# Turning layer-0 state through 32x32 squares and HBM scratch instead of on TensorE, in a gated graph network on one Trainium2 core

## The diff under test

For groups 3 to 15 the layer-0 rows are no longer turned by TensorE. VectorE transposes each 32x32 square of `relu_nat` in its place, the result is written to an HBM scratch tensor (two, used in turn), and four reads bring the squares into `h` in turned order, one for each 32 partitions. ScalarE then casts `h` to `h_hi`, and GpSimd subtracts for `h_lo`. Statistics and mask are made five steps ahead, the normalised rows four steps ahead (three for group 3). The PSUM banks of the two later layers' turns are now one for each layer. Groups 0 to 2 stay on TensorE.

```diff
+    def by_transfer(n):
+
+        return order[n][0] == 0 and order[n][1] >= 3
...
+    SQ = 32
+    QUADS = P // SQ
+    bounce = [nc.dram_tensor(f"bounce{p}", (P, COLS), f32, kind="Internal").ap() for p in range(2)]
+    bounce_by_quadrant = [d.rearrange("(j b) (g i a) -> i b g j a", b=SQ, g=PER, a=SQ) for d in bounce]
...
+        relu_squares = [sb(f"relu_squares{p}", [P, COLS]) for p in range(2)]
...
+            return [Step(n, it) for n in range(max(s - 3, 0), min(s + 6, STEPS)) if slot_of(n) == s and time(n) == when
+                    and not (stage == "transpose" and by_transfer(n))]
+
+        def transpose_bank(st):
+
+            return ps_t[st.n % 2 if st.l == 0 else st.l - 1]
...
+        def first_steps(s, it, lead):
+
+
+            if s + lead == at[(0, 3)] + 1:
+                return [Step(s + lead - 1, it)]
             n = s + lead
-            return [Step(n, it)] if n < STEPS and order[n][0] == 0 and order[n][1] >= done else []
+            return [Step(n, it)] if n < STEPS and order[n][0] == 0 and order[n][1] >= 4 else []
...
+        def transferred(s, it):
+
+            return [Step(s + 1, it)] if s + 1 < STEPS and by_transfer(s + 1) else []
+
+        def transfers(st):
+
+            return st.pair - 1 + st.parity
...
+            def transfer(g, p, count):
+                sp.wait_ge(squares_made, g - 2)
+                sp.dma_start(bounce[p][:, :], relu_squares[p][:, :]).then_inc(bounce_written[p], 16)
+                sp.wait_ge(bounce_written[p], 16 * count)
+                for i in range(QUADS):
+                    sp.dma_start(h[0][p][i * SQ:(i + 1) * SQ, :].rearrange("b (g j a) -> b g j a", g=PER, a=SQ),
+                                 bounce_by_quadrant[p][i]).then_inc(h0_loaded[p], 16)
...
                 load_after(g, g % 2)
+            transfer(3, 1, 1)
             with sp.Fori(0, (GROUPS - 2 - STORES_BEHIND) // 2) as it:
                 for p in range(2):
                     load_after(2 * it + (STORES_BEHIND + p), p)
+                    transfer(2 * it + (STORES_BEHIND + p), p, it + (1 + p))
                     store(2 * it + p, p)
+            transfer(F - 1, 0, (F - 1) // 2 - 1)
+            transfer(F, 1, F // 2)
...
-                if st.l == 0:
+                if st.l == 0 and not by_transfer(st.n):
                     pool.wait_ge(h0_done, st.g + 1)
...
+            def transferred_lo(st):
+
+                pool.wait_ge(h_hi_done[0], st.g + 1)
+                pool.tensor_tensor(h_lo[0][st.parity][:, :], h[0][st.parity][:, :],
+                                   h_hi[0][st.parity][:, :].bitcast(f32), ALU.subtract).then_inc(h_lo_done[0], 1)
...
             def slot(s, it):
+                for st in transferred(s, it):
+                    transferred_lo(st)
...
-                for st in first_steps(s, it, 4, 3):
+                for st in first_steps(s, it, 5):
                     inverse_deviation(st)
...
-                    act.copy(h_hi[0][st.parity][:, :], ps_t[st.n % 2][:, :]).then_inc(h_hi_done[0], 1)
+                    act.copy(h_hi[0][st.parity][:, :], transpose_bank(st)[:, :]).then_inc(h_hi_done[0], 1)
...
-                    act.copy(nat[st.ring][:, :], ps_t[st.n % 2][:, :]).then_inc(nat_done[st.l], 1)
+                    act.copy(nat[st.ring][:, :], transpose_bank(st)[:, :]).then_inc(nat_done[st.l], 1)
...
+            def transferred_hi(st):
+                act.wait_ge(h0_loaded[st.parity], 16 * QUADS * transfers(st))
+                act.wait_ge(z_made[0], st.g - 1)
+                act.copy(h_hi[0][st.parity][:, :], h[0][st.parity][:, :]).then_inc(h_hi_done[0], 1)
...
             def slot(s, it):
+                for st in transferred(s, it):
+                    transferred_hi(st)
...
                     dve.wait_ge(aggregated[0], st.g - 1)
-                    dve.wait_ge(transposed[0], st.g - 1)
+                    if not st.in_loop and st.g0 - 2 < 3:
+                        dve.wait_ge(transposed[0], st.g - 1)
...
+            def square_rows(st):
+
+                dve.wait_ge(relu_done, st.g + 1)
+                if st.in_loop or st.g0 >= 5:
+                    dve.wait_ge(bounce_written[st.parity], 16 * (transfers(st) - 1))
+                dve.wait_ge(diff_done[0], st.g - 1)
+                dve.transpose(relu_squares[st.parity][:, :], relu_nat[st.parity][:, :]).then_inc(squares_made, 1)
...
-                for st in first_steps(s, it, 4, 3):
+                for st in first_steps(s, it, 5):
                     row_statistics(st)
                     mask(st)
                     aggregate_statistics(st)
-                for st in first_steps(s, it, 3, 3):
+                for st in first_steps(s, it, 4):
                     centre(st)
                     scale(st)
+                    square_rows(st)
                 for st in gates(s, it):
...
-                last = transposed_before(st)
-                if last and last.l == 0:
-                    pe.wait_ge(h_lo_done[0], last.g + 1)
-                elif last:
-                    pe.wait_ge(nat_done[last.l], last.g + 1)
-                transpose4(ps_t[st.n % 2], src).then_inc(transposed[st.l], 1)
+                if st.in_loop or (st.l and st.g0):
+                    pe.wait_ge(nat_done[st.l], st.g)
+                elif st.n >= 2:
+                    pe.wait_ge(h_lo_done[0], {0: 1, 1: 3, 2: 2}[st.l])
+                transpose4(transpose_bank(st), src).then_inc(transposed[st.l], 1)
```

More of the change, by code:

```diff
@@ L152, in gnn_residual_kernel @@
         rows_copied, late_out_ready = sem("rows_copied"), sem("late_out_ready")
+        squares_made = sem("squares_made")
+        bounce_written = [sem(f"bounce_written{p}") for p in range(2)]
+        h0_loaded = [sem(f"h0_loaded{p}") for p in range(2)]
         class Step:
@@ L181, in prepared @@
             slot_of = transpose_slot if stage == "transpose" else aggregate_slot
[L182 to L188, removed]
-            n = s + lead
-            return [Step(n, it)] if n < STEPS and order[n][0] == 0 and order[n][1] >= done else []
+            return [Step(n, it) for n in range(max(s - 3, 0), min(s + 6, STEPS)) if slot_of(n) == s and time(n) == when
[5 more added lines that the diff above has]
+                return [Step(s + lead - 1, it)]
+            n = s + lead
+            return [Step(n, it)] if n < STEPS and order[n][0] == 0 and order[n][1] >= 4 else []
[3 more added lines that the diff above has]
+            return st.pair - 1 + st.parity
         def run_slots(eng, slot):
@@ L573, in first_state_lo @@
                     dve.wait_ge(h0_done, st.g - 1)
-                dve.tensor_tensor(h_lo[0][st.parity][:, :], ps_t[st.n % 2][:, :], h_hi[0][st.parity][:, :].bitcast(f32),
+                dve.tensor_tensor(h_lo[0][st.parity][:, :], transpose_bank(st)[:, :], h_hi[0][st.parity][:, :].bitcast(f32),
                                   ALU.subtract).then_inc(h_lo_done[0], 1)
```

## The computation

```python
h = maximum(layernorm(x), 0)
for i in range(3):
    m = einsum('bnd,de->bne', h, weight[i])
    aggr = einsum('bst,bsd->btd', (adj != 0), m)
    gi, gh = aggr @ w_ih.T + b_ih, h @ w_hh.T + b_hh     # each in r, z, n parts
    r, z = sigmoid(i_r + h_r), sigmoid(i_z + h_z)
    n = tanh(i_n + r * h_n)
    h = (1 - z) * n + z * h
out = x + h
```

## Where the time went without the edit

| | us |
|---|---|
| time, median of 3 runs (lowest, highest) | 298.63 (298.36, 298.75) |
| span of the profiled execution | 296.4 |
| TensorE matmul, busy in the profiled execution | 284.1 (96%) |
| VectorE | 238.8 (81%) |
| GpSimd | 216.5 (73%) |
| ScalarE | 170.9 (58%) |

### Profiler output for the unedited kernel

The page is one execution under the profiler, slowest core; times in us unless marked ns, Lnnn a source line. Parts: engine busy times, 40 slices in busy tenths (PEclk is TensorE's granted clock), DMA queues, the critical chain, the costliest instruction groups (busy, mean ns, idle before and its releaser), DMA issues.

```text
span 296.4 us, 5207 instructions
## 1 busy us (share of the span) xinstructions
PE 284.1 (96%) x1541; PEld 238.1 (80%) x1541; DVE 238.8 (81%) x466; ACT 170.9 (58%) x292; POOL 216.5 (73%) x169
## 2 busy tenths in 40 slices
PE   7989899999999999999999999999999999999992
PEld 6767678887888888887888888888888878888881
DVE  3999759699797979889797988979799977355365
ACT  3664557654655654665565566566456656664761
POOL 2599588785796977869597877968687697774671
PEclk9999999999999999999999999999999999999998
DMA  8351002003120302112030201203010100100103
GB/s 218 79 169 42 0 1 73 0 3 106 35 74 0 106 3 64 42 35 71 0 106 0 88 18 35 71 0 106 0 35 1 37 0 0 38 0 1 38 0 106
DMA packets 27359, 13.37 MB, mean 45 GB/s; under 512 B 1616, under 2 KB 27344, under 8 KB 27344
## 3 DMA queue, kind: packets, MB, share of 16 engines
q1 hardware_dynamic: 26544, 12.79, 15.1%
q10 hardware_dynamic: 800, 0.39, 0.5%
HBM read 8.98 MB, written 4.19 MB: 44 GB/s over the span
## 4 chain that ended last, share of the span: by engine, by line
PE 78%; DVE 11%; issue 5%; POOL 2%; DMA 2%; ACT 1%; SPq 0%; DVEq 0%; POOLq 0%
PE ps_g L772 12%; PE ps_r L779 7%; PE ps_r L780 7%; PE ps_r L781 7%; PE ps_t L725 6%; PE ps_z L781 6%; PE ps_z L780 6%; PE ps_z L779 6%; PE ps_hn L779 4%; PE ps_in L779 3%; PE ps_in L780 3%; PE ps_in L781 3%; PE ps_hn L781 3%; PE ps_hn L780 3%; DVE relu_nat L557 3%
## 5 line engine op out<-in xcount | busy, mean ns | idle before, releaser
L322 POOL TENSOR_TENSOR zd<-h,n 128x512 f32<-128x512 f32 x46 | 60.5, 1315 | 33.2 <-ACT n L458 33.2
L458 ACT ACTIVATE n<-rh,bi 128x512 f32<-128x512 f32 x47 | 34.1, 725 | 77.4 <-DVE rh L594 77.4
L588 DVE SCALAR_TENSOR_TENSOR rh<-ps_hn,bh,r 128x512 f32<-128x512 f32 x48 | 35.8, 745 | 42.9 <-issue 38.8
L329 POOL TENSOR_TENSOR zd<-z,zd 128x512 f32<-128x512 f32 x47 | 63.0, 1339 | 5.9 <-ACT z L440 0.2
L335 POOL TENSOR_TENSOR h_lo<-h,h_hi 128x512 fp32r<-128x512 f32 x30 | 41.5, 1382 | 2.9 <-ACT h_hi L471 2.9
L312 POOL TENSOR_TENSOR h<-h_hi,h_lo 128x512 f32<-128x512 f32 x16 | 26.0, 1630 | 22.1 <-DVE h_lo L574 22.1
L434 ACT ACTIVATE r<-ps_r,b_rz 128x512 f32<-128x512 f32 x48 | 32.9, 685 | 15.2 <-PE ps_r L781 15.2
L772 PEld LDWEIGHTS ps_g<-mask_all,nat 128*128 128x128 f32 x256 | 33.5, 191 | 2.8
L594 DVE TENSOR_TENSOR rh<-ps_in,rh 128x512 f32<-128x512 f32 x47 | 32.1, 683 | 3.7 <-PE ps_in L781 3.1
L601 DVE TENSOR_TENSOR h<-n,zd 128x512 f32<-128x512 f32 x45 | 35.0, 778 | 0.0
L772 PE MATMUL ps_g<-mask_all,nat 128*128 128x128 f32 (+1 forms) x256 | 33.7, 274 | 0.0
(11 more groups left out here) (114 smaller groups left out, 673.1 us busy)
## 6 DMA issues: line engine op xcount, KB each, us to landing
x_all<-in_x_dram SPq DMA_DIRECT2D x16, 256.0 KB, 2.9
adj_raw<-in_adj_dram SPq DMA_DIRECT2D x16, 256.0 KB, 3.3
out_dram<-out_rows SPq DMA_DIRECT2D x15, 256.0 KB, 2.3
out_dram<-relu_nat SPq DMA_DIRECT2D x1, 256.0 KB, 2.3
whh_nat<-in_L_gnn_w_hh_dram ACTq DMA_DIRECT2D x1, 192.0 KB, 3.6
w_nat<-in_L_gnn_weight_dram SPq DMA_DIRECT2D x1, 192.0 KB, 4.0
wih_nat<-in_L_gnn_w_ih_dram ACTq DMA_DIRECT2D x1, 192.0 KB, 5.0
bi<-in_L_gnn_b_ih_dram SPq DMA_DIRECT2D x1, 1.5 KB, 4.9
```

The lines of the kernel that those rows point to most:

```text
L322: pool.tensor_tensor(zd[st.ring][:, :], state(st.l, st)[:, :], n_sb[st.ring][:, :], ALU.subtract) \
L329: pool.tensor_tensor(zd[st.ring][:, :], z_sb[st.ring][:, :], zd[st.ring][:, :], ALU.mult) \
L458: act.activation(n_sb[st.ring][:, :], rh[st.ring][:, :], ACT.Tanh, bias=bi[:, 2:3]).then_inc(n_done[st.l], 1)
L588: dve.scalar_tensor_tensor(out=rh[st.ring][:, :], in0=ps_hn[:, :], scalar=bh[:, 2:3], in1=r_sb[st.ring][:, :], op0=ALU.add, op1=ALU.mult). ...
```

## A guess before measuring

TensorE was taken to bound the kernel where the change acts. Turns removed, -5.7 us, plus VectorE waiting, 1.3, plus group 3, 0.4, gave -4.0 us: 294.6 us, range 291.8 to 299.5 us.

## On the chip

Change in run time: +1.6%.

The changed kernel takes 304.18 us (median of 6 runs, 302.76 to 304.39) against 298.71 us before in the same comparison: ratio 1.0164, 95% interval [1.0145, 1.0183]. It is slower by 5.5 us, where 294.6 us (291.8 to 299.5) had been forecast. The profiled execution took 302.76 us with a span of 300.5 us (before: 296.4 us). Executions of a kernel mostly fall into two groups by TensorE's granted clock, about 1.4 us apart (the changed kernel 302.8 to 303.0 us at 0.994 to 0.997 of full speed and 304.1 to 304.4 us at 0.988 to 0.991), so that of the 5.5 us the two profiled executions, both at 0.996 or more, show 4.1 us of span; two executions of 726 and 1,566 us in the experiments are left out of every number.

A forecast was written before the change was run, and what follows sets the result against it.

The forecast's parts named there:

- TensorE bounds the kernel where the change acts: Steady stretch of 200 us: TensorE is busy 198.65 us, VectorE 172.44; all time removed from TensorE lies on the path.
- Thirteen turns of 0.44 us are removed: On TensorE: thirteen turns of four squares, each 0.44 us of weight loads, go away, saving 5.7 us.
- VectorE's sum stays even: VectorE loses thirteen low parts of 0.68 us, gains thirteen turns of about 0.7; 0.1 us more waiting per group, 1.3 us.
- late hand-over: VectorE hands its product to TensorE late and eats the gain: top of the range, 299.5 us.
- Group 3 costs 0.4 us for its shorter lead: At group 3, whose lead is shorter, 0.4 us of waiting is allowed.
- The cast on ScalarE and the low part on GpSimd come off the path: ScalarE's cast and the low part, now on GpSimd, come a step sooner and not on the path.
- The transfer takes 8 to 11 us and stays hidden: Write of 256 KB, read in 2,048 pieces: 8 to 11 us, hidden as squares are ready about 12 us early.
- The strongest way to a slower kernel: VectorE's turn takes 1.2 us, not 0.7, or pieces land a microsecond late: about 0.7 us per group net, 303 us.

## Looking back

### Why the prediction was wrong

The main cause: the squares that the change puts on VectorE ahead of the reset product, and the shift of the normalising by one step, make VectorE hand that product over late, and TensorE waits longer than its removed turns took. Over the run TensorE's matmuls waited 1.7 us for that product in the kernel before and 8.5 us in the changed one, 6.8 us more, against 5.7 us of turns removed; the changed kernel takes 304.2 us, the kernel before 298.7 us. Adding the parts one at a time shows the cause. With three quarters of the layer-0 turns left out on TensorE and nothing else changed the kernel took 295.8 us; with the normalising moved one step ahead it took 299.4 us, with the squares on VectorE 302.9 us, with both 305.4 us, without any transfer. In these kernels VectorE still made the low part of the state as well, about 0.7 us for each group, so the sums are not the price of each part in the changed kernel; but in an early step where this makes no difference, the squares ahead of the product took the step from 7.27 to 7.99 us, by as much as they last (0.71 us).

- *TensorE bounds the kernel where the change acts, and its time comes off in full.* Right in the steady part: with 0.33 us of turns left out per group and nothing added, three steps went from 17.16 to 16.83 us. Over the whole kernel 2.9 of the 4.3 us left out came off.
- *Thirteen turns of 0.44 us are removed, 5.7 us.* Right as to TensorE's work: three steps in a row without waits take 17.02 us in the kernel before and 16.58 us in the changed one (both seen where no wait falls). But in the steady part the changed kernel took 17.36 us.
- *VectorE's sum stays even, so its waits grow by only 0.1 us a group, 1.3 us in all.* This is the step that failed. The sizes were right (the squares took 0.71 us, estimated 0.7; the low part that left VectorE took 0.68), and VectorE was busy for 169.7 of 200 us against 172.4 before. The place was wrong. The low part stood behind the reset product; the squares stand ahead of it, between the scaling and the product for which TensorE waits. TensorE's waits in three steps were 17.18 - 17.02 = 0.16 us before and 17.36 - 16.58 = 0.78 us after: 0.62 us more, six times the allowance, and more than the 0.44 us removed. The forecast named this late hand-over as what could eat the gain, at 299.5 us at most; it came to more.
- *Group 3 costs 0.4 us for its shorter lead.* Mis-sized, and for other reasons: by step 6 the changed kernel was 3.3 us behind, 3.0 of them in step 5 (9.04 us against 6.05), where TensorE waited 1.08 us for a new state and 1.61 us for the reset product. The transfer was in time there. GpSimd's low part of group 3 stood ahead of a difference and an update; put behind them for this group alone, it took 0.83 us off the step. The wait for the reset product stands behind group 4's normalising, which the shift moved there, and its squares: on top of the left-out turns the shift took the step from 6.36 to 7.63 us and the squares to 8.35 us.
- *The cast on ScalarE and the low part on GpSimd come off the path.* Wrong for the low part: at group 3 its place cost the 0.83 us just named. With the squares out of the way, at the end of VectorE's slot, the new state waited 0.78 us for GpSimd, whose difference and update stand behind that low part; the kernel took 303.4 us.
- *The transfer takes 8 to 11 us and stays hidden.* Hidden, right: in the steady part it landed 6.4 us before its use, and one of thirteen casts waited for it, 0.41 us. At about 7.5 us it was a little shorter than estimated.
- *The strongest way to a slower kernel: a VectorE turn of 1.2 us or late pieces, 303 us.* The time was near by luck: the turn took 0.71 us and the pieces were in time. The sum is loose as well: 0.7 us for each of thirteen groups on top of 294.6 us is 303.7 us, and on top of the time before 307.7 us.

Why did no change of order help? A loop tells it: VectorE's run, from the reset product before which it had stood to the end of the third one, and the rest of the loop until VectorE starts the next (means over six loops of three steps in the steady part, from the timelines):

| kernel | run | rest | sum |
|---|---|---|---|
| before | 13.57 | 3.61 | 17.18 |
| changed | 12.62 | 4.74 | 17.36 |
| changed, squares behind the product or last in the slot | 11.73 | 5.64 | 17.37 |
| changed, ScalarE's cast behind its gates | 14.08 | 3.30 | 17.38 |
| changed, squares last and low part earlier | 13.84 | 3.71 | 17.55 |

Taking the squares out made the run 0.9 us shorter and the rest as much longer, as the new state then waited for GpSimd. Taking GpSimd's low part or ScalarE's cast out of the rest put GpSimd's instructions beside VectorE's centring, and the run grew. The two engines exclude each other in these instructions: centring took 0.86 us while GpSimd stood, and 3.40 us beside two GpSimd instructions of 1.27 and 1.29 us, which with its own 0.86 us is the sum, 3.42 us, within 0.02 us; the new state took 0.68 or 1.73 us in the same way. The squares took 0.69 to 0.71 us whether GpSimd worked beside them or not. The Trainium skill (SBUF — State Buffer, section "SBUF: two separate sides") calls the port pair that VectorE and GpSimd share "an exclusive lock, not a bandwidth split": whichever starts first has it for its whole instruction, a GpSimd instruction or one of VectorE's that uses two ports or, against a GpSimd instruction that reads SBUF, has two inputs from SBUF. The trace agrees: centring and the new state, which has two inputs, grew by what GpSimd took, and the squares, with one input, did not.

Open is how much of the shift's 0.54 us in three steps (16.83 to 17.37) is a collision with GpSimd and how much ScalarE's order. The equal sums of 17.36 to 17.38 us in the changed kernel and its first three variants of order are measured, not explained beyond these trades. No run has the squares on VectorE without the low part and without the transfer.

### What to carry to other kernels

Work moved from a busy engine to one with idle time costs what the product behind it is late, not what the engine's busy share suggests: look up which instruction stands next in that engine's order, who waits for it, and how early it must come. Take the part that relieves the bound alone first, then add the new work piece by piece; that shows in a few runs what reordering the finished change does not. Where VectorE's instructions grow by what GpSimd takes beside them, as centring and the new state did here, add the times of both as for one engine.

### What the runs showed of the hardware

- VectorE's transpose of 32x32 squares of a 128x512 float32 tile took 0.69 to 0.71 us in every kernel, beside GpSimd or not, about as much as a 128x512 operation that reads PSUM (0.68 us).
- Reads in 2,048 pieces of 128 bytes were cheap for the DMA engines: from 26,544 to 55,872 packets the queue's share rose from 15.1% of 296.4 us to 25.2% of 300.5 us, so (0.252 x 300.5 - 0.151 x 296.4) x 16 / 29,328 = 0.017 us for each packet that the transfers added, under the 0.027 us of the packets before.
